# Output gates computed in the projection stage, stored and loaded again, with two waits changed in the scan

### Which function is being tuned?

```python
xn = layernorm(x)
q, k, v = [silu(causal_conv(xn @ W.T, taps) + b) for W in (Wq, Wk, Wv)]   # [B, C, T], 4 taps
k = k / max(norm(k), 1e-12)
alpha, beta = sigmoid(xn @ Wa.T + ba), sigmoid(xn @ Wb.T + bb)
def step(S, kt, vt, qt, at, bt):              # S: [B, H, 64, 64]
    upd = vt - at * (S @ kt)
    S = clip(at * S + bt * outer(upd, kt), -5, 5)
    return S, S @ qt
y = scan(step)                                # [B, T, C]
g = silu(xn @ Wg.T + bg)                      # the gates, [B, T, C]
out = x + (y * g) @ Wo.T + moe(xn)            # moe: 8 experts, top 2, capacity 640, FF 512
```

### What was edited?

- The gates leave the slots. In 32 projection steps (4 to 19 and 77 to 92) TensorE computes one 128x1024 block of them in bank 6, half before and half behind its projection, ScalarE applies silu with the bias, and each half is stored (256 KB) to a DRAM scratch.
- In the slots, the gates of a pair of chunks are loaded with the rows of the pair, two DMAs of 256 KB each; the rows' load moves one slot earlier.
- The new state no longer waits for `y_ps`, the matmuls of the new-value part of the outputs.
- The peaks of the keys are read from the copy `kd` in SBUF, not from the bank; the bank is free once it is copied, and GpSimd's scaling of `kd` waits for the peaks.
- GpSimd's product with the gates comes ahead of the old state in every slot.

```diff
+    gate_steps = ([u for u in range(GATES_AT + 3, FIRST)] + [u for u in range(FIRST + E * PACE + 1, ALL)])[:HP * B]
+    FIRST_GATES = FIRST - GATES_AT - 3
 # front, SyncE, around the store of a step
+                n = gate_part(u + 2)
+                if n is not None:
+                    store_gate(n, 0)
                 sp.wait_ge(qkv_ready, u + 1)
                 sp.dma_start(dram["qkv"][...], act_out[:, u % NBUF, :]).then_inc(stored[u % NBUF], 16)
+                if n is not None:
+                    store_gate(n, 1)
 # front, TensorE
+            def gate_half(n, half):
+                hp, b = divmod(n, B)
+                if n == 0 and half == 0:
+                    pe.wait_ge(wgo_in, 48)
+                    pe.wait_ge(cum_used, 2)
+                elif n == FIRST_GATES and half == 0:
+                    pe.wait_ge(oe_ready, E)
+                    pe.wait_ge(gated_ready, 2 * n)
+                else:
+                    pe.wait_ge(gated_ready, 2 * n + half)
+                mm(ps[6][:], wg[:, hp * P:(hp + 1) * P], xT[:, b * T + half * 512:b * T + (half + 1) * 512],
+                   start=True, stop=True).then_inc(gated_ps, 1)
 # in a gate step: gate_half(n, 0), the projection, gate_half(n, 1)
 # front, ScalarE: gate_half(n, 0), first_tap(u), ..., silu(u - 2), squares, gate_half(n, 1)
+            def gate_half(n, half):
+                hp = n // B
+                act.wait_ge(gated_ps, 2 * n + half + 1)
...
+                if n >= 2 and half == 0:
+                    act.wait_ge(gated_out[n % 2], n // 2 * 32)
+                nc.scalar.activation(gate_out[n % 2][:, half * 512:(half + 1) * 512], ps[6][:], ACT.Silu,
+                                     bias=bg[:, hp:hp + 1]).then_inc(gated_ready, 1)
 # stream, SyncE
                 for h in range(2):
                     sp.dma_start(row_in[head[h], j % 2, :], rows(dram["res"], j, h)).then_inc(row_here[j % 2], 16)
+                    sp.dma_start(gate[:, j % 2, h, :, :], dram["gate"][:, tok(2 * j + h)].rearrange("(h p) t -> p h t", p=P)).then_inc(row_here[j % 2], 16)
...
-                if c % 2 == 0 and ok(c):
-                    load_rows(c // 2)
+                if c % 2 == 1 and ok(c + 1):
+                    load_rows((c + 1) // 2)
 # stream, TensorE and ScalarE: gates() and its waits go
-                if ok(c) and bat(c) == 1:
-                    gates(c, f)
 # stream, TensorE: turn_keys and turn_values
                     pe.wait_ge(kt_copied, f)
-                    pe.wait_ge(km_ready, f)
 # stream, GpSimd
             def end_keys(f):
-                pool.wait_ge(kt_copied, f + 1)
+                pool.wait_ge(km_ready, f + 1)
 # stream, VectorE
             def key_peaks(f):
                 dve.wait_ge(kt_copied, f + 1)
-                d.tensor_reduce(col3(kmax, f), by_hp(C_BANK), ...)
+                d.tensor_reduce(col3(kmax, f), kd[:, f % RING_KD, :, :], ...)
             def new_state(c):
                 dve.wait_ge(s_ps, c + 1)
                 dve.wait_ge(stg_ready, c + 1)
-                dve.wait_ge(y_ps, c + 1)
```

More of the change, by code:

```diff
@@ L94, in front @@
         rows_out = sb("rows_out", [P, 2, CT, D])
-        w_in, taps_in, moe_w_in = sems["w_in"], sems["taps_in"], sems["moe_w_in"]
+        w_in, taps_in, moe_w_in, wgo_in = [sems[n] for n in ("w_in", "taps_in", "moe_w_in", "wgo_in")]
         proj_ps, tap_ready, conv_chain, conv_ready = sem("proj_ps"), sem("tap_ready"), sem("conv_chain"), sem("conv_ready")
@@ L98, in front @@
         stored = [sem(f"stored{i}") for i in range(NBUF)]
-        pads, swap_ps, n2_ready, logs, scales = sem("pads"), sem("swap_ps"), sem("n2_ready"), sem("n2_logs"), sem("scales")
+        pads, swap_ps, n2_ready, logs = sem("pads"), sem("swap_ps"), sem("n2_ready"), sem("n2_logs")
         put_done, b1_ps, b1_ready = sem("put_done"), sem("b1_ps"), sem("b1_ready")
@@ L106, in front @@
         res_ready, res_out = sem("res_ready"), sem("res_out")
+        gated_ps, gated_ready, gated_out = sem("gated_ps"), sem("gated_ready"), [sem("gated_out%d" % i) for i in range(2)]
         raw = hidden[0:AROWS].rearrange("p a k t -> p (a k t)")[:, 0:S]
@@ L124, in front @@
         scr = ln_n2
+        gate_out = [t[:].rearrange("p n h -> p (n h)") for t in (dx, softplus)]
         prob = sb("prob", [P, NT, E])
@@ L164, in front, with gate_part @@
         half_expert = next(e for e in range(E) if FIRST + e * PACE + 5 > norm_at[HALF_KEYS - 1])
+        wg, bg = big["wg"], big["bg"]
+        def gate_part(u):
+            return gate_steps.index(u) if u in gate_steps else None
         block = c2.enter_context(nc.Block())
@@ L189, in _, with store_gate @@
                 sp.dma_start(big["bg"][:], dram["bg"].rearrange("(h p) -> p h", p=P)).then_inc(sems["wgo_in"], 16)
+            def store_gate(n, half):
+                hp, b = divmod(n, B)
+                sp.wait_ge(gated_ready, 2 * n + half + 1)
+                sp.dma_start(dram["gate"][hp * P:(hp + 1) * P, b * T + half * 512:b * T + (half + 1) * 512],
+                             gate_out[n % 2][:, half * 512:(half + 1) * 512]).then_inc(gated_out[n % 2], 16)
             for u in range(ALL):
@@ L206, in _ @@
             sp.wait_ge(res_out, 16 * NG)
+            for i in range(2):
+                sp.wait_ge(gated_out[i], HP * B // 2 * 32)
             sp.wait_ge(ab_out, 16 * 4)
@@ L338, in banks_free @@
                         pe.wait_ge(counted, 1)
+                        pe.wait_ge(gated_ready, 2 * FIRST_GATES)
                 elif part == 1:
@@ L370, in _ @@
                     pe.wait_ge(w_in[a], 16)
+                n = gate_part(u)
+                if n is not None:
+                    gate_half(n, 0)
                 if u == 2:
@@ L379, in _ @@
                 last.then_inc(proj_ps, 1)
+                if n is not None:
+                    gate_half(n, 1)
                 if u == GATES_AT + 1:
@@ L472, in gate_logs @@
                     nc.scalar.activation(ab[:, g * 512:(g + 1) * 512], raw[0:3 * H, g * 512:(g + 1) * 512], ACT.Sigmoid).then_inc(ab_ready, 1)
+            def gate_half(n, half):
+                hp = n // B
+                act.wait_ge(gated_ps, 2 * n + half + 1)
+                if n == 0 and half == 0:
+                    act.wait_ge(wgo_in, 48)
+                    act.wait_ge(logs_ready, 2)
+                if n >= 2 and half == 0:
+                    act.wait_ge(gated_out[n % 2], n // 2 * 32)
+                nc.scalar.activation(gate_out[n % 2][:, half * 512:(half + 1) * 512], ps[6][:], ACT.Silu,
+                                     bias=bg[:, hp:hp + 1]).then_inc(gated_ready, 1)
             for u in range(ALL + 2):
+                n = gate_part(u)
+                if n is not None:
+                    gate_half(n, 0)
                 if u < ALL:
@@ L491, in _ @@
             act.wait_ge(n2_ready, 3)
-            nc.scalar.activation(c_now[:], c_now[:], ACT.Exp).then_inc(scales, 1)
-            act.wait_ge(scales, 1)
+            nc.scalar.activation(c_now[:], c_now[:], ACT.Exp).then_inc(logs, 1)
+            act.wait_ge(logs, 3)
         @block.vector
@@ L743, in stream @@
         yc = sb("yc", [P, HP, CK])
-        gate = sb("gate", [P, HP, B, CK])
+        gate = sb("gate", [P, 2, 2, HP, CK])
         yg = sb("yg", [P, 2, HP, CK])
-        wg, wo, bg = big["wg"], big["wo"], big["bg"]
+        wo = big["wo"]
         row_in, row_out = sb("row_in", [P, 2, D]), sb("row_out", [P, 2, D])
@@ L759, in stream @@
          vt_ps, nvc_ready, nv_ready, rows_ready, inv_chain, back_ready, x11_ready, d1_ps, gt_ready, d2_ps, x12_ready,
-         z0_ps, r_ready, w_ps, w_ready, um_ready, s_ps, stg_ready, s_ready, y_ps, yc_ready, gate_ps, gate_ready, yg_ready,
+         z0_ps, r_ready, w_ps, w_ready, um_ready, s_ps, stg_ready, s_ready, y_ps, yc_ready, yg_ready,
          o_ps, o_ready) = [sem(n) for n in (
@@ L763, in stream @@
              "vt_ps nvc_ready nv_ready rows_ready inv_chain back_ready x11_ready d1_ps gt_ready d2_ps x12_ready "
-             "z0_ps r_ready w_ps w_ready um_ready s_ps stg_ready s_ready y_ps yc_ready gate_ps gate_ready yg_ready "
+             "z0_ps r_ready w_ps w_ready um_ready s_ps stg_ready s_ready y_ps yc_ready yg_ready "
              "o_ps o_ready").split()]
@@ L858, in keys_queries @@
                     pe.wait_ge(m_ready, f)
-                if f - LATE >= 1:
-                    pe.wait_ge(gate_ready, 4 * ((f - LATE - 2) // B + 1))
                 for hp in range(HP):
@@ L883, in turn_values @@
                     pe.wait_ge(kt_copied, done)
-                    pe.wait_ge(km_ready, done)
                 if z >= 1:
@@ L966, in chain_y_new @@
                 last.then_inc(y_ps, 1)
[L968 to L979, removed]
             def outputs(j):
@@ L1111, in results @@
                 fn(yc[:], by_hp(Y_BANK), ACT.Copy).then_inc(yc_ready, 1)
[L1113 to L1123, removed]
             for i in range(-1, SLOTS):
@@ L1139, in _ @@
                     values(z + 1)
```

(16 more changed lines are left out.)

### What did one profiled run look like?

The page is one execution under the profiler, slowest core; times in us unless marked ns, Lnnn a source line. Parts: engine busy times, 40 slices in busy tenths (PEclk is TensorE's granted clock), DMA queues, the critical chain, the costliest instruction groups (busy, mean ns, idle before and its releaser), DMA issues.

```text
span 1475.6 us, 58230 instructions
## 1 busy us (share of the span) xinstructions
PE 1251.3 (85%) x25618; PEld 1037.5 (70%) x25618; DVE 1185.5 (80%) x1829; ACT 867.2 (59%) x1751; POOL 631.3 (43%) x632
## 2 busy tenths in 40 slices
PE   4774999988867277999999999999999999999881
PEld 2432665665534266889889889889889889888781
DVE  5898789888999569788788788778778788788715
ACT  3474667666755354666675666666665666664430
POOL 3376000000177253545555555555555555554320
PEclk9699899999997597999999999999999999999985
DMA  9263334333458642323323333333333333331100
GB/s 299 54 203 131 132 118 159 149 118 140 161 180 137 159 87 47 71 51 73 73 60 65 71 66 66 64 67 64 66 68 63 65 67 64 66 70 34 29 8 4
DMA packets 250785, 135.39 MB, mean 92 GB/s; under 512 B 213875, under 2 KB 231546, under 8 KB 250496
## 3 DMA queue, kind: packets, MB, share of 16 engines
q1 hardware_dynamic: 244576, 119.65, 30.2%
q0 software_dynamic: 5952, 11.97, 4.6%
HBM read 68.78 MB, written 64.49 MB: 90 GB/s over the span
## 4 chain that ended last, share of the span: by engine, by line
PE 52%; ACT 6%; DVE 5%; issue 3%; POOLq 0%; POOL 0%; ACTq 0%; DVEq 0%
PE PS L863 8%; PE PS L988 5%; PE PS L946 4%; PE PS L846 4%; PE PS L964 4%; PE PS L956 4%; PE PS L926 4%; PE PS L889 4%; PE PS L936 4%; PE PS L875 3%; PE PS L910 3%; PE PS L902 3%; PE PS L977 2%; ACT gam L1055 2%; DVE prod L1227 2%
## 5 line engine op out<-in xcount | busy, mean ns | idle before, releaser
L624 DVE SCALAR_TENSOR_TENSOR conv<-PS,taps,conv 128x1023 f32<-128x1023 f32 (+2 forms) x288 | 363.4, 1280 | 41.9 <-ACT conv L428 35.0
L377 PE MATMUL PS<-xT,w_qkv 128*128 128x512 f32 x384 | 208.5, 672 | 63.3 <-DVE conv L624 50.6
L377 PEld LDWEIGHTS PS<-xT,w_qkv 128*128 128x128 f32 x384 | 75.1, 211 | 152.5 <-DVE conv L624 75.4
L1180 POOL TENSOR_TENSOR nv<-nv,k_norm 128x512 f32<-128x512 f32 x64 | 66.9, 1045 | 235.8 <-ACT nv L1062 235.8
L428 ACT ACTIVATE conv<-PS,taps 128x1024 f32<-128x1024 f32 x96 | 106.5, 1109 | 76.3 <-PE PS L377 75.0
L1229 DVE TENSOR_REDUCE rows_x<-prod 128x2 f32<-128x2 f32 (+18 forms) x304 | 130.9, 431 | 10.5
L863 PE MATMUL PS<-kq 64*64 64x128 f32 x2048 | 130.6, 279 | 2.8 <-DVE pT L1287 2.1
L438 ACT ACTIVATE act_out<-conv,conv_bias 128x1024 f32<-128x1024 f32 x96 | 110.1, 1146 | 34.0 <-DVE conv L624 30.2
L1169 POOL TENSOR_TENSOR kg<-kq,gb 128x512 f32<-128x512 f32 x64 | 83.9, 1311 | 105.8 <-PE PS L964 99.9
L1055 ACT ACTIVATE gam<-PS,neg_cum 128x64 f32<-128x64 f32 x512 | 111.7, 329 | 16.7 <-PE PS L852 13.4
L1195 POOL TENSOR_TENSOR yg<-yc,gate 128x512 f32<-128x512 f32 x64 | 81.2, 1268 | 87.6 <-issue 53.1
(11 more groups left out here) (220 smaller groups left out, 3031.3 us busy)
## 6 DMA issues: line engine op xcount, KB each, us to landing
qkv_scratch<-act_out SPq DMA_DIRECT2D x96, 512.0 KB, 2.7
kq<-qkv_scratch SPq DMA_DIRECT2D x128, 256.0 KB, 4.0
v_in<-qkv_scratch SPq DMA_DIRECT2D x64, 256.0 KB, 5.3
moe_in<-zero SPq DMA_DIRECT2D x8, 320.0 KB, 6.7
rows_in<-moe_in POOLq DMA_DIRECT2D x8, 320.0 KB, 4.4
moe_out<-rows_out POOLq DMA_DIRECT2D x8, 320.0 KB, 3.1
res<-in_x SPq DMA_DIRECT2D x8, 256.0 KB, 7.0
w<-in_w SPq DMA_DIRECT2D x1, 2048.0 KB, 14.9
```

The lines of the kernel that those rows point to most:

```text
L377: last = mm(ps[2 * (u % 3) + half][:], w[:, a, hp * P:(hp + 1) * P], xT[:, b * T + half * 512:b * T + (half + 1) * 512], start=True, stop= ...
L624: d.scalar_tensor_tensor(out=out, in0=pair_of(u)[:, 0:T - s], scalar=taps[:, hp, a, TAPS - 1 - s:TAPS - s], in1=out, op0=ALU.mult, op1=ALU ...
```

### How fast was the old version?

| | |
|---|---|
| timed, median of 3 | 1470.74 us |
| profiled execution's own time | 1477.16 us |
| its span in the trace | 1475.6 us |
| TensorE matmul busy | 1251.3 us (85%) |
| VectorE busy | 1185.5 us (80%) |
| ScalarE busy | 867.2 us (59%) |
| GpSimd busy | 631.3 us (43%) |
| DMA, mean | 92 GB/s |

### What was predicted before the run?

TensorE was to bound the slots and VectorE the projection: 1470.7 - 86 (gate groups) + 5 (front) + 3 (gate traffic) = 1393 us, 8 in 10 between 1374 and 1414.

### Did it help?

The edit cost 1.5% of the run time.

The changed kernel took 1495.28 us (median of 4 runs, 1483.80 to 1506.92), the kernel before 1469.13 us (median of 4). The ratio is 1.0151, 95% interval 1.0087 to 1.0216: slower by 1.5%, where 1393 us and 5% faster had been forecast. The ratio leaves out the run of 1506.92 us, which was in the slower state of the chip. The profiled execution took 1496.74 us.

What follows compares the result with a forecast made beforehand.

Steps and rivals of the forecast that it cites:

- The gate groups cost 5.4 us in 16 slots, and go: 86 us: Slots: in 16 gate groups TensorE's queue does nothing else for 5.36 us; taking them out saves 16 x 5.4 = 86 us.
- TensorE still bounds the slots, with few us lost: Slots, 646 to 1380 us: TensorE keeps some 650 us of work, VectorE 602; TensorE still bounds, a few us lost.
- The new state, freed from the value outputs' matmuls, sets off VectorE's lag: Slots: VectorE can begin about 1 us earlier without that wait, set off against heavy slots' lag (13 us against TensorE's 11).
- VectorE bounds the projection; ScalarE's 3.5 to 4.5 us a step mostly hides, 5 us for the front: Projection: VectorE's 3.84 us a step bounds; ScalarE reaches 3.5 us, 4.5 with squares; most hides, 5 us added.
- The early steps run into a wait for the expert rows that absorbs a delay: Projection stage, early steps: they also run into a wait for the expert rows, which absorbs a delay; no size given.
- 3 us for the traffic of storing and loading: DRAM traffic: storing and loading the gates, 17 MB each way, adds 3 us.
- The way to the other side: Gate steps: serial matmul and activation pairs add 80 us, gate loads delay keys 1 us in some slots; slower: chance 0.02.

### Why was the prediction wrong?

The forecast was 1393 us; the kernel took 1495 us. The main cause: the gates were put into 32 of the 96 projection steps in a way that ties TensorE and ScalarE into one ring of waits per step. Both gate halves use one PSUM bank. TensorE's next gate half waits for ScalarE's activation of the last one; that stands in ScalarE's queue behind the first tap and an older silu; the first tap waits for the projection; and the next projection stands in TensorE's queue behind the gate half. One turn is 5.7 us at TensorE's full clock, and up to 10.2 us where the clock was down and the squares for the key norms stood in ScalarE's queue, against the 3.84 us of VectorE that paced these steps before. The projection stage ended 91 us later. With the activation of the second gate half moved ahead of silu, and nothing else, the changed kernel's 1495 us fell to 1442 us. A kernel without the key norms of the gate steps took 1497 us with one bank and 1413 us with a second bank for the second half.

Point by point:

- **The gate groups cost 5.4 us in 16 slots, and go: 86 us.** Right. The gate slots fell from 16.7 to 11.5 us on average, 83 us over 16.
- **TensorE still bounds the slots, with few us lost.** Not contradicted, and somewhat too good in size: 881.7 us became 810.6, a gain of 71 us and not 86. The three other slots of four grew by 0.9 us together, 14 us over 16 groups. The gates' loads are not the reason: with 60 of 64 left out the slots still took 807.5 us. From 646 to 1380 us VectorE is now busy for 674.0 us, 601.7 before, against TensorE's 688.3. Most of the rise is that 58 slots start there and not 53 (the forecast counted 56 for the work of before); whether VectorE costs the rest was not tested.
- **The new state, freed from the value outputs' matmuls, sets off VectorE's lag.** No effect seen. With that wait and the old key peaks put back the kernel took 1496 us, the changed one 1495.
- **VectorE bounds the projection; ScalarE's 3.5 to 4.5 us a step mostly hides, 5 us for the front.** This is the step that failed: 5 us were put down for the overlap, 91 us were lost with the traffic included. It added busy times by engine and compared the largest sum with 3.84 us. That is sound only where an engine can work ahead; here the queues allowed no work ahead. The sum for ScalarE was near (1.11 + 1.14 + 2 x 0.69 = 3.6 us), but a turn adds TensorE's gate half and projection to tap, silu and gate activation: 0.96 + 1.88 + 1.11 + 1.14 + 0.68 = 5.77 us against 5.72 seen. The order was in the diff, and the durations of tap, silu and projection were in the trace of before. The forecast also had no term for the first gate matmuls, which waited 11.89 us for VectorE to free their bank and made the fifth step 8 us late.
- **The early steps run into a wait for the expert rows that absorbs a delay.** Right: TensorE waited 8.47 us for these rows before and not at all after, and the delay shrank from 62 us at the twentieth step to 49 us at the twenty-ninth.
- **3 us for the traffic of storing and loading.** Not contradicted: with two banks, and without the norms of the gate steps, the last first tap came 10 us later than before, gates' work and stores together, where 8 us had been put down. With nearly all loads of the gates left out the slots took 3 us less.
- **The way to the other side: 32 steps drawn out by 2.5 us each by the serial pairs of matmul and activation, 80 us, about 1480 us.** That was nearly what happened (91 us, 1495 us), and a slower time had been given 2 chances in 100. The rival was named, but which waits it closes was not worked out.

TensorE's lower clock makes the loss larger and is not the main cause. The granted clock in 72 to 135 us, the first gate steps, was 0.95 before, 0.72 in the changed kernel, 0.92 with the activation moved, and 0.94 with two banks. But with the ring left as it is, one bank and no norms in the gate steps, it was 0.88, and that kernel took 1497 us all the same. By an estimate from the ring's length at the full clock, 63 of the 101 us by which the gate steps were drawn out are the ring, the rest mostly the clock.

### What carries over to other kernels?

Before work is moved into a stage where "another engine is the bottleneck", write down the ring of waits that it closes: follow it from queue to queue until it returns to its start, and divide its length by the number of steps that it spans. If that is above the bottleneck's time per step (here 5.7 us against 3.84), the ring sets the pace, whatever the busy shares are. Look as well for what the first use of a shared bank waits for (11.89 us here). Two cheap ways out, both measured here: put the activation that frees the bank ahead of work in its queue that nobody in the ring waits for (52 to 54 us), or give the halves a bank each, so that a turn spans two steps (84 us).

### What did the runs show that had not been expected?

- The new state's wait for the value outputs' matmuls held VectorE for 53 us before (700 to 1380 us). It shrank to 11 us once TensorE's gate groups were out of the slots, with the wait itself still in place, and removing it gave nothing: 1495 us against 1496. The idle time before an instruction is not what removing its wait gains.
- Leaving out nine sets of TensorE's norm matmuls (1.84 us each) from steps that are held by a ring changed nothing: 1497 us against 1495.
- In the slots TensorE sometimes stands still in the middle of a row of 32 like matmuls, with nothing in the profile to wait for. The changed kernel, TensorE's timeline, 13 and 19 matmuls of one row of 32:

```profile
949.86 0.57 PE L990 MATMUL PS<-r,xt 64*64 64x64 f32 x13
951.12 0.80 PE L990 MATMUL PS<-r,xt 64*64 64x64 f32 x19 [0.69 <-issue]
```

  Its cause is open.
